# Steps at the last five changes of phase in the order of a table

## What was changed

For phases 2 to 6, the list between two loops is no longer put together from `weave` and `spread` but read from a table of step names. The steps are the same, and so are the jobs' banks; the loops, and the changes into phases 0 and 1 and out of phase 6, keep their order. Below, the table into phase 5 is whole, that into phase 2 is cut to its first and last lines, and the others are left out.

```diff
+ORDER = {
+    2: """
+        scores_cross.cross.0.0.0 mix.self.1.0.0 turn.self.1.0.2 turn.self.1.0.3 scores_cross.cross.0.0.1
+        share.self.1.1.2 mix.self.1.0.1 ctx.1.0 turn.self.1.1.0 turn.self.1.1.1 scores_cross.cross.0.0.2
+        mix.self.1.1.0 scores_cross.cross.0.0.3 share_cross.cross.0.0.0 turn.self.1.1.2 turn.self.1.1.3
+        scores_cross.cross.0.1.0 scores_cross.cross.0.1.1 mix.self.1.1.1 round.experts.0 share_cross.cross.0.0.2
+        ctx.1.1 turn_cross.cross.0.0.0 scores_cross.cross.0.1.2 turn_cross.cross.0.0.1 scores_cross.cross.0.1.3
...
+        share_cross.cross.1.1.2 mix_cross.cross.1.0.1 coT.1.0 turn_cross.cross.1.1.0 round.experts.9
+        turn_cross.cross.1.1.1 mix_cross.cross.1.1.0 split.experts.8 scale_mlp.1 finish.experts.7
+        turn_cross.cross.1.1.2 round.experts.10 turn_cross.cross.1.1.3 split.experts.9 cdense.1.0
+        mix_cross.cross.1.1.1 finish.experts.8 half.1 round.experts.11 coT.1.1 split.experts.10 cdense.1.1
+        finish.experts.9 split.experts.11 xvT2.0 end.1 finish.experts.10 xlT2.0 finish.experts.11
+        round.experts.12 round.experts.13 split.experts.12 round.experts.14 split.experts.13 finish.experts.12
+        round.experts.15 split.experts.14 finish.experts.13 round.experts.16 split.experts.15 finish.experts.14
+        round.experts.17 split.experts.16 finish.experts.15 split.experts.17 finish.experts.16 finish.experts.17""",
...
+    5: """
+        w2.0.0 norm_ln.0 half.0 norm_ln.1 round.q.0 k2.0.0 round.q.1 mrow.0 split.q.0 scale_ln.0 round.q.2
+        k2.0.1 split.q.1 finish.q.0 k2.0.2 nT2.0 scale_ln.1 round.q.3 w2.0.1 split.q.2 finish.q.1 split.q.3
+        finish.q.2 nT2_low.0 end.0 finish.q.3 q2.0.0 q2.0.1 k2.0.3 nT2.1 k2.1.0 q2.0.2 q2.0.3 round.o.0 v2.0.0.0
+        round.o.1 scores.media.0.0.0 split.o.0 v2.0.0.1 scores.media.0.0.1 scores.media.0.0.2 k2.1.1 round.o.2
+        w2.1.0 scores.media.0.0.3 half.1 k2.1.2 share.media.0.0.0 v2.0.1.0 split.o.1 finish.o.0
+        scores.media.0.1.0 nT2_low.1 scores.media.0.1.1 round.o.3 split.o.2 share.media.0.0.2 k2.1.3 w2.1.1
+        end.1 finish.o.1 q2.1.0 scores.media.0.1.2 q2.1.1 split.o.3 scores.media.0.1.3 turn.media.0.0.0
+        finish.o.2 q2.1.2 turn.media.0.0.1 share.media.0.1.0 q2.1.3 v2.0.1.1 mrow.1 finish.o.3""",
...
+}
+
+
+def in_order(ph):
+
+    old = PHASES[ph.index - 1]
+    steps = [tuple(int(x) if x.isdigit() else x for x in step.split(".")) for step in ORDER[ph.index].split()]
+    return [(ph, 0, s) if s in ph.prologue or s in ph.once else (old, ITERS - 1, s) for s in steps]
+
+
 def between(ph):
 
 
@@ -469,6 +554,8 @@
         return [(ph, 0, s) for s in ph.pre]
     if ph is None:
         return [(PHASES[-1], ITERS - 1, s) for s, _ in PHASES[-1].weave([], [])]
+    if ph.index in ORDER:
+        return in_order(ph)
     old = PHASES[ph.index - 1]
     steps = [(ph, 0, s) if early else (old, ITERS - 1, s) for s, early in old.weave(ph.norms, ph.pre)]
     once = [(ph, 0, s) for s in ph.once]
```

More of the change, by code:

```diff
@@ L462 @@
     PHASES.append(Phase(_i, PHASES[-1].after if PHASES else {}))
+ORDER = {
[5 more added lines that the diff above has]
+        ctx.1.1 turn_cross.cross.0.0.0 scores_cross.cross.0.1.2 turn_cross.cross.0.0.1 scores_cross.cross.0.1.3
+        dense.1.0 share_cross.cross.0.1.0 round.experts.1 dense.1.1 norm_cross.1 mix_cross.cross.0.0.0
+        turn_cross.cross.0.0.2 turn_cross.cross.0.0.3 mix_cross.cross.0.0.1 coT.0.0 split.experts.0
+        scale_cross.1 ck.1 round.experts.2 share_cross.cross.0.1.2 split.experts.1 turn_cross.cross.0.1.0
+        turn_cross.cross.0.1.1 nT.1 mix_cross.cross.0.1.0 spread_cross.1.0 finish.experts.0 round.experts.3
+        turn_cross.cross.0.1.2 turn_cross.cross.0.1.3 split.experts.2 cdense.0.0 half.0 mix_cross.cross.0.1.1
+        cq.1 coT.0.1 finish.experts.1 cv.1 round.experts.4 split.experts.3 finish.experts.2
+        scores_cross.cross.1.0.0 scores_cross.cross.1.0.1 scores_cross.cross.1.0.2 cdense.0.1 spread_cross.1.1
+        round.experts.5 scores_cross.cross.1.0.3 share_cross.cross.1.0.0 split.experts.4 norm_mlp.0
+        scores_cross.cross.1.1.0 scores_cross.cross.1.1.1 share_cross.cross.1.0.2 end.0 finish.experts.3
+        scale_mlp.0 split.experts.5 turn_cross.cross.1.0.0 turn_cross.cross.1.0.1 finish.experts.4
+        scores_cross.cross.1.1.2 mix_cross.cross.1.0.0 scores_cross.cross.1.1.3 finish.experts.5
+        share_cross.cross.1.1.0 turn_cross.cross.1.0.2 norm_mlp.1 round.experts.6 round.experts.7
+        turn_cross.cross.1.0.3 split.experts.6 round.experts.8 split.experts.7 finish.experts.6
+        share_cross.cross.1.1.2 mix_cross.cross.1.0.1 coT.1.0 turn_cross.cross.1.1.0 round.experts.9
[6 more added lines that the diff above has]
+        round.experts.17 split.experts.16 finish.experts.15 split.experts.17 finish.experts.16 finish.experts.17""",
+    3: """
+        gate1.0.0.0 up1.0.0.0 xvT2.1 up1.0.0.1 up1.0.0.2 norm_ln.0 gate1.0.0.1 xlT2.1 half1.0.0.2 gate1.0.1.0
+        up1.0.1.0 up1.0.1.1 up1.0.1.2 half1.0.1.2 up1.0.1.3 gate1.0.1.1 half1.0.1.3 gate1.1.0.0 up1.1.0.0
+        gate1.1.0.1 scale_ln.0 up1.1.0.1 up1.1.0.2 up1.1.1.0 gate1.1.1.0 half1.1.0.2 up1.1.1.1 half1.1.1.2
+        up1.1.1.2 gate1.1.1.1 half1.1.1.3 norm_ln.1 round.q.0 up1.1.1.3 down.0 end.0 round.q.1 split.q.0 k2.0.0
+        round.q.2 k2.0.1 scale_ln.1 split.q.1 k2.0.2 finish.q.0 round.q.3 nT2_low.0 nT2.0 split.q.2 finish.q.1
+        k2.0.3 split.q.3 down.1 mrow.0 finish.q.2 finish.q.3 end.1 q2.0.0 round.o.0 q2.0.1 q2.0.2 q2.0.3
+        v2.0.0.0 round.o.1 scores.media.0.0.0 scores.media.0.0.1 split.o.0 nT2.1 scores.media.0.0.2 k2.1.0
+        k2.1.1 round.o.2 k2.1.2 v2.0.0.1 scores.media.0.0.3 share.media.0.0.0 scores.media.0.1.0
+        scores.media.0.1.1 v2.0.1.0 nT2_low.1 split.o.1 finish.o.0 round.o.3 share.media.0.0.2 k2.1.3 mrow.1
+        split.o.2 q2.1.0 scores.media.0.1.2 q2.1.1 finish.o.1 turn.media.0.0.0 turn.media.0.0.1 v2.0.1.1
+        split.o.3 scores.media.0.1.3 q2.1.2 q2.1.3 finish.o.2 share.media.0.1.0 finish.o.3""",
+    4: """
+        oT2.0.0.0 turn.media.0.0.2 turn.media.0.0.3 round.w.0 oT2_low.0.0.0 v2.1.0.0 scores.media.1.0.0
+        scores.media.1.0.1 share.media.0.1.2 oT2.0.0.1 turn.media.0.1.0 round.w.1 scores.media.1.0.2
+        turn.media.0.1.1 oT2_low.0.0.1 v2.1.0.1 scores.media.1.0.3 norm_ln.0 split.w.0 round.w.2 wo.0.0
+        share.media.1.0.0 half.0 norm_ln.1 oT2.0.1.0 turn.media.0.1.2 turn.media.0.1.3 oT2_low.0.1.0 split.w.1
+        v2.1.1.0 scores.media.1.1.0 finish.w.0 scores.media.1.1.1 oT2.0.1.1 turn.media.1.0.0 share.media.1.0.2
+        turn.media.1.0.1 oT2_low.0.1.1 v2.1.1.1 round.w.3 scale_ln.0 scale_ln.1 split.w.2 scores.media.1.1.2
+        scores.media.1.1.3 wo.0.1 end.0 oT2.1.0.0 share.media.1.1.0 turn.media.1.0.2 turn.media.1.0.3
+        oT2_low.1.0.0 finish.w.1 share.media.1.1.2 split.w.3 nT2.0 oT2.1.0.1 turn.media.1.1.0 turn.media.1.1.1
+        nT2.1 oT2_low.1.0.1 finish.w.2 wo.1.0 nT2_low.0 finish.w.3 w1.0.0 round.w.4 w1.0.1 oT2.1.1.0 half.1
+        turn.media.1.1.2 round.w.5 split.w.4 turn.media.1.1.3 round.w.6 nT2_low.1 w1.0.2 split.w.5 oT2_low.1.1.0
+        oT2.1.1.1 finish.w.4 round.w.7 oT2_low.1.1.1 w1.0.3 wo.1.1 split.w.6 end.1 w1.1.0 w1.1.1 finish.w.5
+        split.w.7 finish.w.6 w1.1.2 finish.w.7 w1.1.3""",
+    5: """
[7 more added lines that the diff above has]
+        finish.o.2 q2.1.2 turn.media.0.0.1 share.media.0.1.0 q2.1.3 v2.0.1.1 mrow.1 finish.o.3""",
+    6: """
+        oT2.0.0.0 turn.media.0.0.2 turn.media.0.0.3 v2.1.0.0 oT2_low.0.0.0 scores.media.1.0.0 oT2.0.0.1
+        turn.media.0.1.0 scores.media.1.0.1 round.w.0 share.media.0.1.2 round.w.1 turn.media.0.1.1 oT2_low.0.0.1
+        scores.media.1.0.2 split.w.0 v2.1.0.1 scores.media.1.0.3 norm_ln.0 share.media.1.0.0 wo.0.0 norm_ln.1
+        round.w.2 oT2.0.1.0 half.0 turn.media.0.1.2 split.w.1 finish.w.0 scores.media.1.1.0 turn.media.0.1.3
+        v2.1.1.0 scale_ln.0 scores.media.1.1.1 oT2_low.0.1.0 share.media.1.0.2 scale_ln.1 oT2.0.1.1
+        turn.media.1.0.0 turn.media.1.0.1 round.w.3 scores.media.1.1.2 v2.1.1.1 oT2_low.0.1.1 wo.0.1 split.w.2
+        scores.media.1.1.3 share.media.1.1.0 end.0 oT2.1.0.0 turn.media.1.0.2 turn.media.1.0.3 finish.w.1
+        share.media.1.1.2 oT2_low.1.0.0 split.w.3 nT2.0 oT2.1.0.1 turn.media.1.1.0 turn.media.1.1.1
+        oT2_low.1.0.1 nT2_low.0 nT2_low.1 nT2.1 finish.w.2 wo.1.0 half.1 finish.w.3 w1.0.0 w1.0.1 round.w.4
+        round.w.5 split.w.4 oT2.1.1.0 turn.media.1.1.2 turn.media.1.1.3 round.w.6 oT2_low.1.1.0 w1.0.2 split.w.5
+        oT2.1.1.1 finish.w.4 oT2_low.1.1.1 w1.0.3 round.w.7 wo.1.1 split.w.6 finish.w.5 end.1 split.w.7
+        finish.w.6 finish.w.7 w1.1.0 w1.1.1 w1.1.2 w1.1.3""",
+}
```

## The computation

```python
x = _L0_xattn_ref(x, ctx_1024, ...)          # softmax(x memT) mem, sigmoid gate, rmsnorm
x = _L1_xattn_ref(x, ctx_1024, ...):
    x = x + where(vm, ctx @ v_dense, ctx @ l_dense)      # 16 heads, causal, rotary
    x = x + cctx @ cdense_w                              # cross-attention, 16 heads of 8
    x = x + where(vm, v_mlp(rms_norm(x)), l_mlp(rms_norm(x)))   # silu(gate) * up, down; inner 688
x = _L2_xattn_ref(x, ctx_1024, mask, ...):
    x = x + tanh(attn_gate) * (softmax(mask(q k^T)) v) @ Wo     # 16 heads of 64
    x = x + tanh(ff_gate) * gelu(layernorm(x) @ W1) @ W2        # inner 1024
x = _L3_xattn_ref(...)                        # the same with other weights
```

## Where the time went without the edit

| | |
|---|---|
| median of 3 runs | 1441.96 us (1438.76 to 1447.83) |
| profiled execution | 1446.72 us, span 1444.9 us |
| TensorE busy | 1355.3 us (94%) |
| VectorE busy | 856.7 us (59%) |
| ScalarE busy | 739.8 us (51%) |
| GpSimd busy | 432.9 us (30%) |
| mean granted TensorE clock | 0.975 |
| chain that ended last | TensorE 55%, issue 23%, GpSimd 12%, VectorE 7%, ScalarE 2% |

### Profiler output for the unedited kernel

One profiled execution on the slowest core, in us unless ns is written; L12 is line 12 of the kernel. 1 busy time (PEld: TensorE's weight loads), 2 busy tenths in 40 slices (PEclk: granted clock), 3 DMA queues, 4 the chain that ended last, 5 costly groups with the idle time before them and its releaser, 6 DMA issues.

```text
span 1444.9 us, 31757 instructions
## 1 busy us (share of the span) xinstructions
PE 1355.3 (94%) x10706; PEld 1096.5 (76%) x10706; DVE 856.7 (59%) x1813; ACT 739.8 (51%) x2813; POOL 432.9 (30%) x574
## 2 busy tenths in 40 slices
PE   7978999999996999999899999989889999998999
PEld 6744555555554999999688888789867888887899
DVE  4754666666667855764555555666635555556664
ACT  2334676656676422223656565643355665657432
POOL 2354676665655000000222232310102222323000
PEclk9989999999997999999999999999989999999999
DMA  5230000000000200001000000020001000000000
GB/s 182 80 120 1 5 5 5 4 4 1 4 1 1 96 0 0 0 1 59 5 5 5 4 4 4 1 96 0 0 1 63 6 4 7 4 0 1 9 22 29
DMA packets 13494, 30.30 MB, mean 21 GB/s; under 512 B 2528, under 2 KB 9056, under 8 KB 12768
## 3 DMA queue, kind: packets, MB, share of 16 engines
q1 hardware_dynamic: 13408, 29.23, 5.8%
HBM read 27.13 MB, written 2.10 MB: 20 GB/s over the span
## 4 chain that ended last, share of the span: by engine, by line
PE 55%; issue 23%; POOL 12%; DVE 7%; ACT 2%; POOLq 0%; DVEq 0%; ACTq 0%
PE bank L899 50%; PE bank L912 6%; POOL p L1864 4%; POOL kbd L1864 2%; POOL xT L1864 1%; DVE stats L1324 1%; DVE pT L1294 1%; POOL xn L1829 1%; POOL o L1864 1%; POOL kbd L1845 1%; POOL rstd L1811 1%; ACT p L1657 1%; DVE nmax L1399 1%; POOL kbd L1855 1%; DVE xn L1378 1%
## 5 line engine op out<-in xcount | busy, mean ns | idle before, releaser
L1399 DVE TENSOR_REDUCE nmax<-bank 128x4 f32<-128x512 f32 x256 | 164.7, 685 | 108.6 <-PE bank L899 107.3
L899 PE MATMUL bank<-w_ff_rounded,hT_rounded 128*128 128x256 f32 x944 | 220.6, 288 | 7.4 <-ACT w_ff_rounded L1771 2.6
L1294 DVE COPY pT<-bank 128x512 f32<-128x512 f32 x256 | 164.2, 680 | 105.5 <-PE bank L912 105.2
L1657 ACT ACTIVATE p<-bank,nmax 128x128 f32<-128x128 f32 x512 | 180.7, 394 | 61.0 <-DVE nmax L1399 60.9
L1864 POOL TENSOR_TENSOR p<-p,rshare 128x512 f32<-128x512 f32 x128 | 132.2, 1054 | 246.9 <-DVE rshare L1406 246.9
L899 PE MATMUL bank<-xT_rounded,w_ff_rounded 128*128 128x256 f32 x864 | 197.0, 285 | 3.5 <-issue 2.4
L899 PE MATMUL bank<-xT_rounded,kbd_rounded 128*128 128x256 f32 x608 | 173.2, 285 | 0.0
L899 PEld LDWEIGHTS bank<-w_ff_rounded,hT_rounded 128*128 128x128 f32 x944 | 166.1, 196 | 9.0 <-ACT v L1594 3.0
L899 PE MATMUL bank<-xn_rounded,w_ff_rounded 128*128 128x256 f32 x608 | 172.6, 284 | 0.0
L899 PEld LDWEIGHTS bank<-xT_rounded,w_ff_rounded 128*128 128x128 f32 x864 | 149.5, 193 | 4.6 <-issue 3.1
L899 PE MATMUL bank<-kbd,hT 64*128 64x128 f32 (+2 forms) x1280 | 144.2, 354 | 3.6 <-ACT p L1657 3.4
(11 more groups left out here) (167 smaller groups left out, 3004.2 us busy)
## 6 DMA issues: line engine op xcount, KB each, us to landing
ctxT<-in_ctxT SPq DMA_DIRECT2D x32, 128.0 KB, 2.4
w_ff<-in_w1b SPq DMA_DIRECT2D x6, 640.0 KB, 6.4
w_att<-in_w2a SPq DMA_DIRECT2D x1, 3072.0 KB
w_att<-in_w3a SPq DMA_DIRECT2D x1, 3072.0 KB
w_att<-in_w1a SPq DMA_DIRECT2D x1, 2304.0 KB
hT<-in_xT SPq DMA_DIRECT2D x8, 256.0 KB, 3.0
o<-in_x SPq DMA_DIRECT2D x8, 256.0 KB, 2.8
w_ff<-in_w2b SPq DMA_DIRECT2D x1, 2048.0 KB, 7.8
```

The costliest lines, as they stand in the source:

```text
L899: return pe.matmul(dst, lhsT, rhs, start=first, stop=last)
L1294: dve.tensor_copy(dst, src).then_inc(sems[s[0], "copied"], 1)
L1399: dve.tensor_reduce(nmax[:, s[4], :], bank[:, :].rearrange("p (h t) -> p h t", h=QUAD), AX_X, ALU.max, negate=True).then_inc(sems[s[0], "m ...
L1657: t = act.activation(p[:, part], bank[:, part], ACT.Exp, bias=nmax[:, g, j:j + 1], accum_out=rsum[:, g, j:j + 1])
```

## A guess before measuring

The whole effect was taken to be how long in-order engines wait for one another at five phase changes. Terms 5 + 1.5 + 4 + 3 = 13 us, less about 1, gave 12 us: 1442 to 1430 us, range 1414 to 1443 (8 of 10).

## On the chip

The edit saved 2.3% of the run time.

The changed kernel takes 1410.33 us (median of 4 runs, 1410.09 to 1410.93) beside 1442.9 us (1438.76 to 1447.83) for the kernel before: a ratio of 0.9767, 95% interval 0.9742 to 0.9791, 2.3% faster (the quotient of the two medians is 0.9774).

A forecast was written before the change was run, and what follows sets the result against it.

The forecast's parts named there:

- within 1% as the likelier case: Whole kernel: a time within 1% of before had chance 0.53, faster by over 1% 0.42, slower 0.05.
- the wait for the addition that empties the bank of the first key product: Change into phase 5: TensorE's 3.8 us wait shrinks by 3 us, with the addition right behind the first norm.
- the wait for copies of keys: Change into phase 5: 2 us off a 3.4 us wait, with the second output product ahead of the last key product.
- the clock: Granted clock: 1 to 2 us off at the change into phase 5, 1 us at that into phase 2.
- 3 us of idle time: Change into phase 2: 3 us off TensorE's 5.6 us in four waits for copies of turned probabilities, by finer mixing.
- the sum of 4 us: Change into phase 2: 3 us of idle time and 1 us of clock taken off.
- The other three changes: Changes into phases 3, 4 and 6: said to lose less, about 1 us off each.
- pieces that come late: Weight-rounding pieces at the changes of phase: about 1 us lost because some now come late.
- The strongest way to the other side: Rounding pieces directly ahead of their producer hold ScalarE up, each change gains a 1 to 2 us wait: 1450 us.
- the most that an order could win: All five changes: about 45 us idle time and 25 us slow clock above the loops, mostly a dependent chain's drain.

## Afterwards

### Why the prediction was wrong

The prediction gave 1430 us in a range of 1414 to 1443, within 1% as the likelier case; the kernel took 1410.33 us. The direction, the stretches and the mechanism (in-order engines that keep one another waiting less at the changes of phase) were right; the sizes were not. Its terms add up to 13.5 us and not to the 13 it wrote, which changes little.

The main cause of the 2.3%: the order of the phases' own steps at the five changes lets TensorE wait less for PSUM banks and operands, and with the shorter gaps its granted clock no longer falls to half speed at four of the five changes. With only that order taken from the table and the pieces of weight rounding spread evenly as before, the kernel took 1413.84 us beside 1445.3 for the kernel before, and saved 33.9 of the 36.4 us that the five changes gave; with only the pieces at the table's places it took 1440.91 us beside 1445.3. Of the 36.5 us between the two profiled spans, 19.5 are idle time of TensorE and 17.0 are busy time, that is clock.

Step by step (a phase is one part of a layer; the change into phase 5 is that from the third layer's feed-forward to the fourth's attention):

- At the change into phase 5 the prediction took 3 us off the wait for the addition that empties the bank of the first key product, and 2 us off the wait for copies of keys. These were real and a little larger: the waits went from 3.8 to 0.8 us and from 3.4 us to nothing. The step that failed is that the sum stopped at two waits. The same list of waits had two more, 2.6 us for the copy of v (the values) and 2.3 us for that of hT, and the sum left them out although the table moves those steps too. The idle time there fell by 9.8 us, from 12.4 to 2.6, not by 5.
- For the clock it took 1.5 us there and 1 us at the change into phase 2 (from self- and cross-attention to the experts). This is the term most undersized. Four half-speed stretches of 3.4 us lay in the change into phase 5 and none does after; busy time fell by 6.4 us. With three gaps filled with matmuls that compute nothing, and every wait left in place, this change was 6.0 us shorter and had no half-speed stretch (the fourth went too, though the gap ahead of it was left open). That is 0.44 us for each of the 13.7 us at half speed. The Trainium skill (TensorE: Matmul & The Clock Gate, Terms) puts the penalty at the throttled time times one minus the clock ratio, which would be 6.8 us as an estimate; the measured 6.0 to 6.4 us lie just below. In all five changes the clock gave 16.9 us where the sum had 2.5; some 4 us of that can be the chance of the execution profiled, which at 1446.72 us stood 3.8 us above the median of the kernel before.
- At the change into phase 2 it took 3 us of idle time off. Wrong in kind: TensorE's idle time there is 16.4 us beside 16.6, and its wait for copies of turned probabilities 5.2 us beside 5.6. The 4.7 us saved there are clock (20.5 us at half speed beside 30.7), and up to 3.1 us of them chance, for with the old order this stretch took from 98.0 to 101.2 us in five traces. So the sum of 4 us was near by accident. Why its waits did not shrink was not tested.
- The other three changes, into the third layer's attention, its feed-forward and the fourth's feed-forward, were to give about 1 us each. They gave 6.1, 4.4 and 5.0 us, of which 2.9, 2.9 and 3.8 us are idle time and the rest clock. The rows by stretch showed their idle time and clock, and their waits were not priced one by one; each had two to four gaps of TensorE of 1.2 to 2.7 us.
- About 1 us was to be lost by pieces that come late. It was not: the places of the pieces gave about 2.5 us on top of the new order (410.15 against 412.7 us in the five stretches). By themselves, in the old order, they made the change into phase 5 1.3 us longer.
- The strongest way to the other side, that pieces put directly ahead of their producers hold ScalarE up and the time is 1450 us, did not come about; no stretch is longer than before.

The share of the pool that the order won was also misjudged. The prediction put the most that an order could win at 45 us of idle time and 25 us of slow clock, called most of it the drain of a dependent chain (TensorE out of work while the last steps of the old phase pass through the other engines), and took 12 of the 70 us; the changed kernel took 36.4. At the change into phase 5 the idle time was no drain: five steps moved by hand (the addition, the second output product and its end, and two key products) took 9.3 of the 16.2 us, and no wait came back at a later job. It was single waits in which a job stood too close behind the last holder of its bank, or behind unrelated work in a queue.

What stays open: which moves count at the changes into phases 3, 4 and 6 was read from the traces and not tried one by one, and how much of the 5.7 and 4.7 us of idle time that is left in those into phases 4 and 6 is a drain is not known.

### What to carry to other kernels

In stretches where TensorE has short waits on in-order engines, list every gap of the stretch, not the longest two, and ask of each whether a step that is ready can stand before it; gaps taken away there add up. Add the clock as a term of its own: its price is in the busy time, read by cutting both traces at the same matmuls and comparing how long TensorE is busy with the same work. Then look at a second trace of the same kernel, or at a stretch that nobody changed, to see how much of such a difference comes and goes by itself: here up to 3.1 us in one stretch. Where one moved step is worth 3 to 4 us in 1443, the time of the kernel does not show it and the cut of the trace does.

### What the runs showed of the hardware

The granted clock fell from 2.4 to 1.2 GHz where TensorE had short gaps: at the change into phase 5 the kernel before had half-speed stretches of 3.4 us at 1049.1, 1055.9, 1083.2 and 1100.3 us, each starting between 0.5 us before and 1.4 us behind the end of a gap of 2.2 to 3.8 us. No length of gap decides it in these traces. With only the addition moved, a half-speed stretch began at 1053.6 us behind a gap of 1.6 us; with only the pieces moved, one began at 1067.0 us behind a gap of 2.0 us. On the other side, gaps of 2.3 and 2.7 us had none behind them in the runs with extra matmuls, and in the changed kernel the changes into phases 3 to 6 had gaps of at most 2.0 us and no half-speed stretch.

It is not the same from one execution to the next. In stretches whose steps were the same, the change into phase 4 took 63.5 us with one half-speed stretch in three traces and 62.0 us without one in two, with the same 8.5 us of idle time in all of them. The kernel before spread over 1437.4 to 1448.2 us in its runs, the changed one over 1410.1 to 1410.9 us: with the gaps went most of the spread. That spread is clock: executions of the kernel before at 1438.4 us had a mean granted clock of 0.982, those at 1448.2 us one of 0.974. This is some 23 us more at half speed for 9.8 us of time, about 0.4 us for each (an estimate from these means), close to the 0.44 above. The Trainium skill (TensorE: Matmul & The Clock Gate, What's actually happening) states of the start of a kernel that its number of slow matmuls varies from run to run; these traces show the same in its middle.
